# Attention beside the up projection on half rows: factor pairs a step apart, loads tied to the odd row, rows ahead of values

### Which function is being tuned?

```python
x = L0_attn_x                                   # 2 x 512 x 512
xn = layernorm(x)
# attention 0: 32 heads of 16, 8 key heads, rotary, causal, S = 512
scores = where(causal, einsum('bhsd,bhtd->bhst', xq, keys) * scale, -inf)
out = einsum('bhst,bhtd->bhsd', softmax(scores), values) @ w_o
# feed-forward 0: H = 512, I = 1792, R = 4; each linear has a low-rank factor
w_eff = w * (su @ sv)                           # gate, up, down
d = silu(xn @ gate_eff.T) * (xn @ up_eff.T)
x = x + out + d @ down_eff.T
# a second layer follows: sigmoid attention and a LoRA feed-forward, both untouched here
```

### What does the change do?

Within a step TensorE now does the projection halves first, then the values, then the score pieces. Row transposes stand at the head of their step, and ScalarE copies and sends the row in the same step, ahead of the evacuation of the values. The pieces move to steps 0 to 5 and 7 to 10 of a period, and the even row to step 1. The two factors of a pair stand in two neighbouring steps and take one projection half's place each, and VectorE combines each one step behind. Two lower halves are run ahead at the start. The weight loads, the factor table of the down projection (now in three pieces) and the late stores are issued at the head of a period, behind the landing of the previous group's odd row. The first group's odd-numbered maxima pieces use the narrow ring.

```diff
@@ -887,15 +887,15 @@
             mm.then_inc(self.half_mm[0 if low else 1] if begins else self.mm, 1)
 
 
-LEAD, PERIOD = 7, 12
+LEAD, PERIOD, LOW_AHEAD = 7, 12, 2
 HALVED_FROM, WHOLE_FROM = 4, 4 * (UpInRing.LAST_HALVED + 1) - 4 + 4
 MAX_PIECES = [((3, 0),), ((3, 1),), ((3, 2),), ((3, 3),), ((1, 0), (1, 1)), ((1, 2), (1, 3))] + [((2, h), (0, h)) for h in range(REP)]
 MAX_END = [1, 2, 3, 4, 6, 8, 10, 12, 14, 16]
 KEY_PIECES = [(3, 3), (0, 3), (1, 3), (2, 3), (1, 1), (0, 1), (2, 2), (0, 0), (0, 2), (1, 2)]
 PIECES = len(KEY_PIECES)
 ODD_ROWS_END, EVEN_ROWS_FROM = 8, 6
-PIECE_AT, FIRST_MAX_AT = [0, 2, 3, 4, 5, 6, 8, 9, 10, 11], list(range(10))
-VALUES_AT, ODD_ROWS_AT, EVEN_ROWS_AT = 1, 8, 2
+PIECE_AT, FIRST_MAX_AT = [0, 1, 2, 3, 4, 5, 7, 8, 9, 10], list(range(10))
+VALUES_AT, ODD_ROWS_AT, EVEN_ROWS_AT = 1, 8, 1
 BLOCK_OF = {(j, i): sum(NJ - m for m in range(j)) + i - j for j, i in KEY_PIECES}
 
 
@@ -931,9 +931,15 @@
 
 def factor_at(step):
 
-    if step == HALVED_FROM + 1:
-        return 1
-    return step // 16 + 1 if step % 16 == 0 and 1 <= step // 16 < CH0 - 1 else None
+    o, r = divmod(step, 16)
+    if o == 0 and r in (HALVED_FROM + 1, HALVED_FROM + 2):
+        return 1, r - HALVED_FROM - 1
+    return (o + 1, r - 1) if 1 <= o < CH0 - 1 and r in (1, 2) else None
+
+
+def in_products(step):
+
+    return factor_at(step)[1] == 0 and step >= 16
 
 
 def halves(step):
@@ -943,12 +949,14 @@
 GATE_TANH_AT = {(0, 1): 14, (CH0 - 2, 1): 208}
 UP_HIDDEN_AT = {(0, 0): 12, (CH0 - 2, 1): 212}
 LATE_PAIR_HI_AT, LATE_PAIR_LO_AT = {6: 4, 8: 5}, {8: 4, 12: 5}
-LATE_STORE, LATE_PAIR = {22: 0, 34: 1, 46: 2}, [(4, (0,)), (4, (1,)), (5, (0, 1))]
+FIRST_LATE_STORE, LATE_STORE, LATE_PAIR = 10, {2: 1, 4: 2}, [(4, (0,)), (4, (1,)), (5, (0, 1))]
+UP_LOAD = {1: 3, 2: 4, 3: 5, 5: 6, 6: 7, 7: 8, 9: 9, 10: 10, 11: 11, 13: 12, 14: 13}
+LRD0_LOAD, DOWN_LOAD = {8: (slice(0, 896), slice(CH0 * P, CH0 * P + D)), 12: (slice(896, CH0 * P),)}, {15: (0, 1), 16: (2, 3)}
 LR0_FIRST = D + 4 * P
 LR0_REST = [slice(LR0_FIRST + 6 * n * P, LR0_FIRST + 6 * (n + 1) * P) for n in range(4)]
 LR0_HI_AT, LR0_LO_AT = {9: 0, 22: 1, 38: 2, 54: 3}, {12: 0, 24: 1, 41: 2, 55: 3}
 LRD0_PARTS = [slice(CH0 * P, CH0 * P + D)] + [slice(448 * n, 448 * (n + 1)) for n in range(4)]
-LRD0_HI_AT, LRD0_LO_AT = {88 + 16 * n: n for n in range(5)}, {90 + 16 * n: n for n in range(5)}
+LRD0_HI_AT, LRD0_LO_AT = {106: 0, 112: 1, 122: 2, 156: 3, 161: 4}, {108: 0, 115: 1, 124: 2, 158: 3, 163: 4}
 DOWN_FACTOR = {212: 0, 215: 1, 218: 2}
 DOWN_COMBINE, DOWN_HI, DOWN_LO = {213: 0, 216: 1, 219: 2}, {214: 0, 217: 1, 220: 2}, {214: 0, 217: 1, 220: 2}
 HIDDEN_HI, HIDDEN_LO = {215: 0, 218: 1}, {216: 0, 219: 1}
@@ -983,27 +991,32 @@
         def rows_of(g):
             return 64 * ((g + 1) % 2), (g // 2) % 2
 
-        wide = Ring([e.bank[3], e.bank[5], e.bank[4]], [(e.rope_products, 16), (up.eff[1], 1), (up.eff[0], 1)])
+        def max_ring(g, p):
+
+            return narrow if g == 0 and p % 2 else wide
+
+        wide = Ring(e.bank[3:6], [(e.rope_products, 16), (up.eff[0], 1), (up.eff[1], 1)])
         narrow = Ring(e.bank[6:8], [(e.v_out, 1), (e.v_out, 2)])
         up.first_factors = e.bank[4:6]
         up.first_products = {0: (e.rope_products, 20), 1: (e.rope_products, 20), 2: (e.rope_products, 24)}
         for step in range(STEPS):
+            if rows_at(step):
+                g, half = rows_at(step)
+                wide.place(("minus_max", g, half), neg_copied, 2 * g + half + 1)
+            if values_at(step) is not None:
+                narrow.place(("values", values_at(step)), att_out, values_at(step) + 1)
+            if factor_at(step) and in_products(step):
+                up.place_factor(wide, *factor_at(step))
             if maxima_at(step):
                 g, p = maxima_at(step)
-                wide.place(("maxima", g, p), reduced, NJ * REP * g + MAX_END[p])
+                max_ring(g, p).place(("maxima", g, p), reduced, NJ * REP * g + MAX_END[p])
                 if (g, p) == (GROUPS - 1, PIECES - 1):
                     up.place_product(wide)
             if keys_at(step):
                 g, p = keys_at(step)
                 narrow.place(("keys", g, p), exp_done, PIECES * g + p + 1)
-            if values_at(step) is not None:
-                narrow.place(("values", values_at(step)), att_out, values_at(step) + 1)
-            if rows_at(step):
-                g, half = rows_at(step)
-                wide.place(("minus_max", g, half), neg_copied, 2 * g + half + 1)
-            if factor_at(step):
-                for k in range(2):
-                    up.place_factor(wide, factor_at(step), k)
+            if factor_at(step) and not in_products(step):
+                up.place_factor(wide, *factor_at(step))
 
         def load_stack(sp, g):
             b, kv = g // KV, g % KV
@@ -1028,43 +1041,32 @@
                 pool.memset(f32(kst[r:r + STK, slot, :]), 1.0).then_inc(ones, 1)
             pool.wait_ge(ones, 4)
 
-        def row_near(step):
-
-            for near in range(step - 3, step + 3):
-                if rows_at(near):
-                    g, half = rows_at(near)
-                    return neg_row[half], 16 * (g + 1)
-
         def sync(sp):
             def store(g):
                 sp.wait_ge(att_out, g + 1)
                 sp.dma_start(e.att_dram[g // KV, g % KV], att[:, g % 2, :]).then_inc(att_stored[g % 2], 16)
 
             for step in range(STEPS):
-                if step % 16 == 3 and step // 16 < CH0 - 1:
-                    o = step // 16 + 2
-                    if 2 < o < CH0:
-                        if row_near(step):
-                            sp.wait_ge(*row_near(step))
-                        up.sp_load(sp, o)
-                    if o == 6:
+                n, rel = divmod(step - LEAD, PERIOD)
+                if step == FIRST_LATE_STORE:
+                    stage.store_late_pair(*LATE_PAIR[0])
+                if rel == 0 and 1 <= n:
+                    sp.wait_ge(neg_row[0], 16 * min(n, GROUPS))
+                    if n + 2 < GROUPS:
+                        load_stack(sp, n + 2)
+                    if n in UP_LOAD:
+                        up.sp_load(sp, UP_LOAD[n])
+                    if n == min(LRD0_LOAD):
                         sp.wait_ge(e.lr0_lo, 2 + len(LR0_REST))
-                        sp.dma_start(lrd_raw, d["lrd0"]).then_inc(e.lrd0_in, 16)
-                    if o >= CH0 - 1:
-                        first = 2 * (o - CH0 + 1)
-                        sp.wait_ge(up.eff[1], o)
-                        for chunk in range(first, first + 2):
-                            e.down0.sp_load(sp, chunk)
-                n, rel = divmod(step - LEAD, PERIOD)
-                if rel == 0 and 1 <= n and n + 2 < GROUPS:
-                    sp.wait_ge(neg_row[0], 16 * n)
-                    load_stack(sp, n + 2)
+                    for cols in LRD0_LOAD.get(n, ()):
+                        sp.dma_start(lrd_raw[:, cols], d["lrd0"][:, cols]).then_inc(e.lrd0_in, 16)
+                    for chunk in DOWN_LOAD.get(n, ()):
+                        sp.wait_ge(up.eff[1], CH0 - 1 + chunk // 2)
+                        e.down0.sp_load(sp, chunk)
+                    if n in LATE_STORE:
+                        stage.store_late_pair(*LATE_PAIR[LATE_STORE[n]])
                 if values_at(step - 2) is not None:
                     store(values_at(step - 2))
-                if step in LATE_STORE:
-                    n = LATE_STORE[step]
-                    sp.wait_ge(neg_row[1], 16 * (n + 1))
-                    stage.store_late_pair(*LATE_PAIR[n])
 
         def gpsimd(pool):
             def mask_keys(g, p):
@@ -1080,8 +1082,8 @@
                 if step in HIDDEN_LO:
                     e.down0.pool_hlo(pool, 0, HIDDEN_LO[step])
                 for k in range(2):
-                    if factor_at(step - 3 - k):
-                        up.pool_lo(pool, factor_at(step - 3 - k), k)
+                    if factor_at(step - 3 - 2 * k) and factor_at(step - 3 - 2 * k)[1] == k:
+                        up.pool_lo(pool, *factor_at(step - 3 - 2 * k))
                 if step in LATE_PAIR_LO_AT:
                     stage.pool_late_pair(LATE_PAIR_LO_AT[step])
                 if keys_at(step):
@@ -1130,18 +1132,19 @@
                     own = LR0_REST[LR0_HI_AT[step]]
                     act.activation(e.lr0[:, own], e.lr0_raw[:, own], ACT.Copy).then_inc(e.lr0_hi, 1)
                 if step in LRD0_HI_AT:
-                    stack_hi(act, e.lrd0, lrd_raw, LRD0_PARTS[LRD0_HI_AT[step]], e.lrd0_in, 16, lrd_hi)
+                    part = LRD0_HI_AT[step]
+                    stack_hi(act, e.lrd0, lrd_raw, LRD0_PARTS[part], e.lrd0_in, 32 if part < 3 else 48, lrd_hi)
                 for k in range(2):
-                    if factor_at(step - 1 - k):
-                        up.act_hi(act, factor_at(step - 1 - k), k)
+                    if factor_at(step - 2 - 2 * k) and factor_at(step - 2 - 2 * k)[1] == k:
```

(70 more changed lines are left out.)

### What does the profiler show before the change?

How to read it: one execution, slowest core, us unless ns; L and a number is a source line. 1 busy time by engine, 2 the same in 40 slices (tenths; PEclk the granted TensorE clock), 3 DMA queues, 4 the chain that set the end, 5 groups by cost and what they waited for, 6 DMA issues and landing times.

```text
span 665.4 us, 11308 instructions
## 1 busy us (share of the span) xinstructions
PE 638.9 (96%) x4136; PEld 517.3 (78%) x4136; DVE 421.1 (63%) x990; ACT 297.5 (45%) x558; POOL 242.9 (37%) x243
## 2 busy tenths in 40 slices
PE   8998899979999999999999999999999999999998
PEld 7887666766777777776788888888888888888886
DVE  7968767755777767775467665377555665645502
ACT  4333555544555555465543425254434444343321
POOL 4696223212322333123234627703233333323442
PEclk9999999998999989999999999999999999999999
DMA  8366433252134322221154520500010110012011
GB/s 337 145 188 136 103 103 92 65 131 79 47 78 96 92 61 35 78 98 49 48 166 165 178 88 2 161 1 33 32 33 33 48 48 33 32 33 79 1 64 63
DMA packets 24254, 55.78 MB, mean 84 GB/s; under 512 B 4036, under 2 KB 5288, under 8 KB 23112
## 3 DMA queue, kind: packets, MB, share of 16 engines
q1 hardware_dynamic: 23400, 54.74, 28.0%
q10 hardware_dynamic: 800, 0.33, 0.2%
HBM read 43.39 MB, written 11.54 MB: 83 GB/s over the span
## 4 chain that ended last, share of the span: by engine, by line
PE 86%; DVE 5%; DMA 3%; issue 2%; ACT 2%; ACTq 1%; DVEq 0%
PE bank L52 18%; PE bank L53 18%; PE bank L54 18%; PE bank L884 17%; PE bank L1262 6%; PE bank L1248 3%; DMA q_stack<-minus_max_rows 3%; PE bank L1222 2%; DVE up_w_eff L843 2%; DVE bank L1158 2%; PE bank L108 1%; ACT probs L1114 1%; PE bank L344 1%; PE bank L180 1%; PE bank L833 1%
## 5 line engine op out<-in xcount | busy, mean ns | idle before, releaser
L1158 DVE CUSTOM_DVE_ANT_0 bank<-bank,mask 128x512 f32<-128x512 f32 (+3 forms) x256 | 122.2, 511 | 46.4 <-PE bank L1222 43.4
L1114 ACT ACTIVATE probs<-bank 128x512 f32<-128x512 f32 x160 | 92.5, 597 | 74.5 <-PE bank L1248 71.9
L884 PE MATMUL bank<-x0T_hi,up_w_hi 64*128 64x512 f32 x416 | 107.7, 422 | 0.7 <-DVE hidden L290 0.7
L884 PE MATMUL bank<-x0T_lo,up_w_hi 64*128 64x512 f32 x416 | 103.3, 401 | 0.0
L884 PE MATMUL bank<-x0T_hi,up_w_lo 64*128 64x512 f32 x416 | 102.4, 395 | 0.0
L1076 POOL TENSOR_SCALAR_AFFINE_SELECT probs<-probs 128x512 f32<-128x512 f32 x64 | 40.9, 638 | 162.9 <-ACT probs L1114 162.9
L382 POOL TENSOR_TENSOR down_h_lo<-hidden,down_h_hi 128x512 fp32r<-128x512 f32 x49 | 63.8, 1303 | 85.2 <-ACT down_h_hi L377 85.2
L217 POOL TENSOR_TENSOR up_w_lo<-up_w_eff,up_w_hi 128x512 fp32r<-128x512 f32 x50 | 67.8, 1362 | 51.5 <-ACT up_w_hi L213 51.3
L52 PE MATMUL bank<-down_w_hi,down_h_hi 128*128 128x512 f32 (+1 forms) x202 | 78.7, 390 | 0.0
L53 PE MATMUL bank<-down_w_hi,down_h_lo 128*128 128x512 f32 (+1 forms) x202 | 78.4, 388 | 0.0
L1222 PE MATMUL bank<-k_stack,q_stack 48*128 48x512 f32 (+3 forms) x256 | 67.7, 316 | 10.4 <-DVE row_max L1158 10.2
(11 more groups left out here) (189 smaller groups left out, 1401.6 us busy)
## 6 DMA issues: line engine op xcount, KB each, us to landing
w_raw<-in_w_gate_up SPq DMA_DIRECT2D x25, 512.0 KB, 4.3
w_raw<-in_w_down SPq DMA_DIRECT2D x25, 256.0 KB, 2.9
q_stack<-q_hi SPq DMA_DIRECT2D x32, 128.0 KB, 4.1
att<-att_T SPq DMA_DIRECT2D x16, 256.0 KB, 2.4
lr_raw<-in_lr SPq DMA_DIRECT2D x1, 2048.0 KB, 12.6
q_hi<-rope_hi SPq DMA_DIRECT2D x8, 256.0 KB
q_lo<-rope_lo SPq DMA_DIRECT2D x8, 256.0 KB
q_stack<-q_lo SPq DMA_DIRECT2D x16, 128.0 KB, 4.1
```

The costliest lines, as they stand in the source:

```text
L884: mm = pe.matmul(self.product_bank(o, b, k)[:, :], w[rows, o % 2, c, k, :], x[b][rows, c, :], start=begins and at == 0, stop=not begins an ...
L1114: act.activation(pt[:, block_of(g, j, i), :, :], narrow.bank(("keys", g, p))[:, :].rearrange("p (h s) -> p h s", h=REP), ACT.Exp).then_inc ...
L1158: dve.tensor_tensor_reduce(out=own, in0=own, in1=e.mask[:, S - w:S], scale=1.0, scalar=NEG, op0=ALU.add, op1=ALU.max, accum_out=rmax[:, 1 ...
```

### How long did it take before?

| what | value |
|---|---|
| median of 3 executions | 665.6 us (665.52 to 667.17) |
| the profiled execution's own time | 667.12 us, its span 665.4 us |
| busy: PE, PEld, DVE, ACT, POOL | 638.9, 517.3, 421.1, 297.5, 242.9 us |
| chain that ended last | PE 86%, DVE 5%, DMA 3%, issue 2%, ACT 2% |
| PE in the stretch 340 to 440 us, behind the stage | busy all the time, granted clock 1.00 |

### What was predicted before the run?

The prediction took TensorE to bound the stage of the change. Bank waits 7, late rows 6 and clock 5, less 3 for new waits, gave 15 us, from 665.6 to about 651 us, between 645 and 661.

### Faster or slower?

Change in run time: -2.2%.

| | before | changed |
|---|---|---|
| median | 666.15 us (665.52 to 667.17) | 651.43 us (650.16 to 651.92) |
| ratio, 95% interval | | 0.9775 (0.9753 to 0.9796) |
| span of the profiled execution | 665.4 us | 650.2 us |
| PE busy | 638.9 us | 631.7 us |

The kernel became 14.7 us faster; 15 us were forecast.

What follows compares the result with a forecast made beforehand.

Steps and rivals of the forecast that it cites:

- The bound: Stage of the change: TensorE works nearly all the time from 80 to 336 us, so its savings reach the end.
- The factor term: TensorE's seven waits of about 1.46 us for wide banks: factors a step apart remove 7 of 10.2 us.
- The row term: Late rows of minus maxima: loads behind the odd row and rows sent earlier remove 6 of 6.8 us.
- The clock: Granted clock below 1.00 in four stretches, three around late rows: 5 of 6.8 us lost is won back.
- The new waits: Transposes nearer to their negation and the narrow ring's second bank wanted sooner after the values: 3 us lost.
- The narrow ring, which it feared: Second bank of the narrow ring, wanted sooner after the values: part of the 3 us put on new waits.
- The sum: Whole kernel: 7 + 6 + 5 - 3 = 15 us gained, from 665.6 to about 651 us.
- The other three terms: Gains forecast from bank waits, late rows and the granted clock: 7, 6 and 5 us.
- The other side: Each of 16 groups waits once 1.5 us for a bank, 24 us against 18 saved: about 672 us; slower 0.12.

Runs made afterwards that it cites:

- the first four experiments: Changed kernel with loads put back, 651.25 us, or factor pair back in one step, 658.43; kernel before with loads alone moved, 658.81, or factors alone apart, 655.85.

### Why the forecast time was right, and where its steps were not

- **The bound.** The prediction said that TensorE bounds the stage and that what is saved there reaches the end. It does: the profiled span fell by 15.2 us, of which 8.0 us are waits of TensorE and 7.2 us its busy time, and TensorE is busy all the time behind the stage in both kernels.
- **The main cause.** Two things made the kernel faster. First, VectorE no longer combines two factors in a row ahead of row maxima that are ready. With the two factors of a pair put back into one step in the changed kernel, it took 658.4 us and not 651.4. With them a step apart as the only change, the kernel before took 655.9 us and not 665.2; with nothing but VectorE's two combines moved behind the maxima, it took 658.7 us and not 665.1. Second, the rows of minus maxima now land in time. With only the bulk loads moved (and the 864 KB factor table of the down projection cut in three), the kernel before took 658.8 us and not 665.2. With loads and factors both moved it took 648.3 us, so that these two parts, without the new order, are enough for the whole gain.
- **The factor term.** The prediction took 7 us as gone of 10.2 us in which TensorE waited, seven times 1.46 us, for a PSUM bank that the row maxima free. Measured: the seven waits are gone, and 4.0 us of shorter waits for the combined weights came in (1.6 + 1.5 + 0.9), net 6.2 us. The reason given failed, however. It was that two factors and the maxima press into three PSUM banks at once. With the pair left in one step and the three banks as they were, and only VectorE's combines moved behind that step's maxima, the same seven waits fell from 10.2 to 1.9 us, and the time to 658.7 us. TensorE did wait for VectorE to free a bank, but VectorE freed it 1.3 us late, because two combines stood in its queue ahead of maxima whose scores were ready first. The Trainium skill, "TensorE: Matmul & The Clock Gate", section "Architectural detail: the array is 16× 32×32, not 1× 128×128", says that VectorE's queue is strictly first in, first out. The trace agrees: in the kernel before, the maxima of scores issued at 105.98 us began at 108.01 us, right behind the combines.
- **The row term.** The prediction took 6 us as gone of 6.8 us in which TensorE waited for late rows of minus maxima, by the loads' new place and by sending the row a step earlier. Measured: all of it gone. The reason was incomplete. Either part is enough: with the loads put back to their old place, the changed kernel took 651.3 us, as fast as with them, and of the row waits 0.9 us came back, one row; with the loads alone moved, the kernel before had 0.3 us of them. What the new order gives is distance. In both orders the odd row landed 11.0 to 11.2 us after the 864 KB load was issued; the old order wanted it after 6.9 us, the new one after 10.3 us. Of these 3.4 us, 2.4 are the values, which now stand between the even row, which lets the load go, and the odd one, and which the prediction did not count; only 1.0 us is the earlier sending that it named. This is worked out for the longest wait, 4.2 us. Where the kernel before had waited 2.0 us for a row, the changed kernel's transposes wait 1.4 us for the negation, so that there a part was exchanged and not saved.
- **The clock.** The prediction took 5 us as won back of 6.8 us lost to a lower granted clock. Measured in the two profiled executions: 5.2 us, by an estimate from the granted clock of each stretch. Before, three of the four slow stretches lie around rows that came 2.0 and 4.2 us late. The fourth, 0.89 from 240 to 255 us (0.50, the level of 1.2 GHz, in its first 3 us), follows one of the seven waits of 1.46 us; behind the other six the clock stayed at 1.00. The changed kernel has one such stretch, 0.89 between 60 and 75 us, with a wait of 1.9 us in it. The clock also differs from execution to execution: its mean was 0.997 or 1.000 in the four of the changed kernel, and 0.990 to 0.995 in the seven of the kernel before that were timed beside the first four experiments. The profiled execution of the kernel before had 0.990. So the 5.2 us belong to this pair of executions.
- **The new waits.** This is the term that was mis-sized: 3 us forecast, 7.9 us measured. The transposes of the rows wait 4.6 us for the negation of the maxima, where they waited 0.3 us, for a row maximum, before. The prediction named this wait and put it down to their new place at the head of the step. But in the kernel before with only the factors set a step apart, and the transposes where they were, they wait 2.9 us for the negation too, so that most of it comes without the new place. The projection waits 1.2 us more for VectorE's hidden, 1.6 us for GpSimd's low parts of the weights and 0.8 us for the gates, which the prediction did not name. The narrow ring, which it feared, cost nothing that can be seen: no wait for the exponential is left, and 2.1 us of such waits, which it did not count as a gain, are gone.
- **The sum.** Against 4.9 us more of new waits than forecast stand these 2.1 us, a wait of 0.8 us of an early factor for a row maximum, which is gone, and about 2 us of TensorE's busy time that no row explains. The other three terms came out within 1 us each. That the sum was 15 us, with 14.7 measured, is luck: the misses offset each other.
- **The other side.** The forecast's case for a slower kernel, one long wait for a bank in each of 16 groups, did not come: the longest of the eleven waits for a combined weight was 0.5 us, and the transposes waited for the negation five times, 1.4 us at the longest.
- **Left open.** Whether the new order costs time where loads and factors have been moved is not settled: without it the kernel took 648.3 us (ratio 0.9753, 0.9716 to 0.9790), with it 651.4 us (0.9775, 0.9753 to 0.9796). Their traces wait 9.0 and 12.9 us. Moving the loads and cutting the largest of them weren't tried apart. VectorE's order gives 6.4 us of the 9.4 us that setting the factors a step apart gave; the other 3 us have no cause shown. The maxima of the first group in two rings weren't tried alone.

### What carries over to other kernels?

When an engine waits for a ring of buffers, look at the order of the engine that frees them before adding buffers or spreading the work: here three moved lines, combines behind maxima instead of ahead, took the waits for a bank from 10.2 to 1.9 us. When a small transfer lands late, measure from the issue of the bulk ahead of it and not from its own issue: what counted here is how much time the schedule leaves between that bulk and the need, and moving either end was enough. Two parts that aim at the same wait do not add up: price them together, once, and ask whether one of them is enough.

### What was unexpected?

A row of 4 KB on ScalarE's DMA queue landed at nearly the same distance from the 864 KB load on SP's queue, whether it was itself issued 2.7 or 6.6 us behind the load. In four kernels the row was issued 2.7, 3.8, 4.1 and 6.6 us behind the load, and the scores that wait for it began 10.8, 11.1, 11.0 and 11.2 us behind the load. Among these four, a row that follows the bulk later loses nothing by it, and one that follows sooner waits longer. The bulk is not the load alone: 512 KB of weights go out just ahead of it and the stacked queries and keys behind it; 2.18 MB moved in the 12 us from 138 us on in the kernel before.

The Trainium skill, "DMA: Bandwidth & Descriptors", section "Queues, rings and completion order", says that the queues of SP and ScalarE run on the same 16 DMA engines, and that a completion signal lands only after all earlier writes of its DMA engine, across its queues. The four distances agree with that; no run here tells it apart from plain sharing of the engines' time.
